# Linear attention and FFN block: key bias moved from TensorE to VectorE, keys finished as a sum on GpSimd, key tiles rescheduled

### What does this kernel compute?

```python
def feature_map(x): return jax.nn.elu(x) + 1.0
q = feature_map(x @ Wq.T + bq)
k = feature_map(x @ Wk.T + bk)
v = x @ Wv.T + bv                                   # q, k, v split into heads
KV = einsum('bhsd,bhsm->bhmd', k, v)
Z = 1.0 / (einsum('bhsd,bhd->bhs', q, k.sum(axis=2)) + 1e-06)
attn = einsum('bhsd,bhmd,bhs->bshm', q, KV, Z)
x = layernorm(x + attn @ Wo.T + bo)
h = layernorm(x) * ln1_g + ln1_b
h = gelu(h @ ternary(w1).T + b1)
h = layernorm(h) * ln2_g + ln2_b
x = layernorm(x + h @ ternary(w2).T + b2)
```

### What was edited?

In the steady halves the product of ones with the bias is gone (it stays in the prologue). VectorE adds the bias from a broadcast row while it drains the keys from PSUM into `k_sb`; ScalarE makes relu(-k), relu(k) in place and exp(-relu(-k)), and GpSimd sums the two. Key tiles 0, 1 and 2 are projected around the attention products, tile 3 behind the output projection; the last FFN row tile of half h-2, which stood between the attention products, comes behind the turned attention, the second query projection goes behind tile 3, and the state sum of tiles 2 and 3 goes behind the second FFN product column (`j == 1`). The buffer of the query exponentials is in part another one.

```diff
--- before.py
+++ after.py
@@ -159,7 +159,7 @@
         c1_parts = sb("c1_parts", [P, EC, 2], F32R)
         b1_lo = sb("b1_lo", [P, HC])
         bk_parts = sb("bk_parts", [P, E], F32R)
-        bk_last = sb("bk_last", [2, E])
+        bk_all = sb("bk_all", [P, E])
         row_sign = sb("row_sign", [2, 1])
         bv_all = sb("bv_all", [P, E])
         bo_all = sb("bo_all", [P, E])
@@ -196,7 +196,12 @@
         x_bo = sb("x_bo", [P, 2, NT, E])
         y1 = sb("y1", [P, NT, E])
         z = sb("z", [P, NT, E])
-        exp_q = z[:].rearrange("p t e -> p (t e)").rearrange("p (c s) -> p c s", c=EC)
+
+        def exp_q(h, c):
+
+            rows = z[:, 2:4] if h.n < 2 and c == 1 else attn[:, 0:2] if c == 1 else z[:, 0:2]
+            return rows.rearrange("p t e -> p (t e)")
+
         ht_hi, ht_lo = at_hi, at_lo
         g = sb("g", [P, HC, TOK])
         g_hi = sb("g_hi", [P, 2, HC, TOK], F32R)
@@ -235,6 +240,7 @@
         wkv_raw = attn[:].rearrange("p t e -> p (t e)").rearrange("p (c e) -> p c e", c=EC)
         wo_raw = y2[:, 0, 0:EC, :]
         bk_row = y2[0:2, 1, NT - 1, :]
+        bk_last = y2[0:2, 1, 1, :]
         w1_raw = g[:, 0:4, :].rearrange("p a s -> p (a s)")
         w2_raw = g[:, 4:8, :].rearrange("p a s -> p (a s)")
 
@@ -264,6 +270,8 @@
         exp_q_made = sem("exp_q_made")
         q_made = sem("q_made")
         exp_k_made = sem("exp_k_made")
+        v_taken = sem("v_taken")
+        k_made = sem("k_made")
         state_summed = sem("state_summed")
         state_step = sem("state_step")
         kv_made = sem("kv_made")
@@ -384,6 +392,11 @@
                     rows = pool.tensor_tensor(x_bo[:, h.par, t], x_bo[:, h.par, t], bo_all[:], ALU.add)
                 rows.then_inc(x_bo_made, 1)
 
+            def make_k(h, t):
+
+                pool.wait_ge(exp_k_made, h.at(NT, t + 1))
+                pool.tensor_tensor(k_sb[:, t], exp_k[:, t % 2], k_sb[:, t], ALU.add).then_inc(k_made, 1)
+
             pool.wait_ge(rows_loaded, 48)
             rows_plus_bo(Half(0))
             rows_plus_bo(Half(1))
@@ -461,7 +474,13 @@
                                        ALU.add).then_inc(x1_e_made, 1)
 
             def half(h):
+                if h.n < NH - 2:
+                    make_k(h.ahead(2), 0)
+                    make_k(h.ahead(2), 1)
                 power1(h)
+                if h.n < NH - 2:
+                    make_k(h.ahead(2), 2)
+                    make_k(h.ahead(2), 3)
                 pool.wait_ge(r1_made, h.at(4, 4))
                 if h.n >= 1:
                     power2(h.ahead(-1))
@@ -545,7 +564,7 @@
                         k += 1
                 mm.then_inc(f_filled, 1)
 
-            def project_kv(t, mu, xt_hi=xt_hi, xt_lo=xt_lo, first=False):
+            def project_kv(t, mu, xt_hi=xt_hi, xt_lo=xt_lo, first=False, bias=False):
 
                 u, bank = mu.take()
                 after(pe, m_drained, u - 1)
@@ -554,17 +573,20 @@
                     if first and w is wkv_lo:
                         pe.wait_ge(w_lo_made, 2)
                     for ec in range(EC):
-                        pe.matmul(M[bank][:], xt[:, ec, t * P:t * P + P], w[:, ec], start=(k == 0), stop=False)
+                        mm = pe.matmul(M[bank][:], xt[:, ec, t * P:t * P + P], w[:, ec], start=(k == 0),
+                                       stop=(not bias and k == 3 * EC - 1))
                         k += 1
                 if first:
                     pe.wait_ge(prep, PREP_BK)
-                pe.matmul(M[bank][:, 0:E], ones_r[:], bk_parts[:], start=False, stop=True).then_inc(m_filled, 1)
-
-            def sum_state(h, kv_drained, tiles=range(NT)):
+                if bias:
+                    mm = pe.matmul(M[bank][:, 0:E], ones_r[:], bk_parts[:], start=False, stop=True)
+                mm.then_inc(m_filled, 1)
+
+            def sum_state(h, keys_made, count, tiles=range(NT)):
 
                 if h.par == 0 and h.n >= 2 and 0 in tiles:
                     pe.wait_ge(kv_made, (h.n // 2) * 2 * EC + 2 * EC * h.lap)
-                pe.wait_ge(m_drained, kv_drained)
+                pe.wait_ge(keys_made, count)
                 for t in tiles:
                     for c in range(EC):
                         first = h.par == 0 and t == 0
@@ -678,18 +700,18 @@
             pe.wait_ge(setup_made, SETUP)
             pe.wait_ge(w_hi_made, 2)
             for t in range(NT):
-                project_kv(t, mu, first=(t == 0))
+                project_kv(t, mu, first=(t == 0), bias=True)
             pe.wait_ge(xt_made, 2)
             project_q(Half(1), 0, fu, at_hi, at_lo)
             project_q(Half(1), 1, fu, at_hi, at_lo)
             pe.wait_ge(prep, PREP_ABS)
             u, bank = tu.take()
             pe.matmul(T[bank][:, 0:2], ones[:], abs_sum[:], start=True, stop=True).then_inc(t_filled, 1)
-            sum_state(Half(0), NT)
+            sum_state(Half(0), m_drained, NT)
             for t in range(NT):
-                project_kv(t, mu, at_hi, at_lo)
-
-            sum_state(Half(1), 2 * NT)
+                project_kv(t, mu, at_hi, at_lo, bias=True)
+
+            sum_state(Half(1), m_drained, 2 * NT)
             pe.wait_ge(prep, PREP_TERN1)
             u, bank = tu.take()
             for j in range(HC):
@@ -728,45 +750,44 @@
                     project_kv(0, mu)
                 attend(h, 0, tu)
                 attend(h, 1, tu)
-                if h.n >= 2:
-                    feed_2(h.ahead(-2), NT - 1, mu)
+                if near:
+                    project_kv(1, mu)
                 attend(h, 2, tu)
                 attend(h, 3, tu)
                 attn_drained = tu.first + tu.k
                 if near:
-                    project_kv(1, mu)
-                    first_keys_drained = mu.first + mu.k
+                    project_kv(2, mu)
                 pe.wait_ge(t_drained, attn_drained)
                 for c in range(EC):
                     turn(tu, [(t, attn[:, t, c * P:c * P + P]) for t in range(NT)])
                 a_turned = tu.first + tu.k
-                if near:
-                    project_q(h.ahead(2), 1, fu)
+                if h.n >= 2:
+                    feed_2(h.ahead(-2), NT - 1, mu)
                 if late:
                     turn_gelu(h.ahead(-1), 1, 0, tu)
                 pe.wait_ge(t_drained, a_turned)
                 if h.n == 0:
                     pe.wait_ge(w_lo_made, 3)
                 project_o(tu)
+                if near:
+                    project_kv(3, mu)
                 if late:
                     for t in range(1, NT):
                         turn_gelu(h.ahead(-1), 1, t, tu)
                 if near:
-                    for t in range(2, NT):
-                        project_kv(t, mu)
-                    kv_drained = mu.first + mu.k
+                    project_q(h.ahead(2), 1, fu)
                 if h.n == 0:
                     w2_times_rows(tu)
                 if near:
-                    sum_state(h.ahead(2), first_keys_drained, range(0, 2))
+                    sum_state(h.ahead(2), k_made, h.at(NT, 2), range(0, 2))
                 h_turned = turn_z(h, tu)
                 if late:
                     feed_2(h.ahead(-1), 0, mu)
-                if near:
-                    sum_state(h.ahead(2), kv_drained, range(2, NT))
                 pe.wait_ge(t_drained, h_turned)
                 for j in range(HC):
                     feed_1(h, j, fu)
+                    if near and j == 1:
+                        sum_state(h.ahead(2), k_made, h.at(NT, NT), range(2, NT))
                     if late and j in FEED_2_AFTER:
                         feed_2(h.ahead(-1), 1 + FEED_2_AFTER.index(j), mu)
                     if h.n == 0 and j == 1:
@@ -858,18 +879,32 @@
                 u, bank = fu.take()
                 act.wait_ge(f_filled, u + 1)
                 after(act, q_made, h.ahead(-1).at(EC, c + 1))
-                act.activation(exp_q[:, c], F[bank][:], ACT.Relu, scale=-1.0,
+                act.activation(exp_q(h, c), F[bank][:], ACT.Relu, scale=-1.0,
                                bias=minus_bq[:, c:c + 1]).then_inc(relu_q_made, 1)
                 act.wait_ge(relu_q_made, h.at(EC, c + 1))
-                act.activation(exp_q[:, c], exp_q[:, c], ACT.Exp, scale=-1.0).then_inc(exp_q_made, 1)
-
-            def keys_values(h, t, mu):
+                act.activation(exp_q(h, c), exp_q(h, c), ACT.Exp, scale=-1.0).then_inc(exp_q_made, 1)
+
+            def take_values(h, t, mu):
                 u, bank = mu.take()
                 act.wait_ge(m_filled, u + 1)
                 act.activation(v_sb[:, t, :, 0:P], M[bank][:, E:2 * E].rearrange("p (c m) -> p c m", c=EC),
-                               ACT.Identity)
+                               ACT.Identity).then_inc(v_taken, 1)
+                return u
+
+            def exp_keys(h, t, u):
+
+                act.wait_ge(m_drained, u + 1)
+                after(act, k_made, h.ahead(-2).at(NT, t - 1))
```

(70 more changed lines are left out.)

### Where does the old version spend its time?

One profiled execution on the slowest core, in us unless ns is written; L12 is line 12 of the kernel. 1 busy time (PEld: TensorE's weight loads), 2 busy tenths in 40 slices (PEclk: granted clock), 3 DMA queues, 4 the chain that ended last, 5 costly groups with the idle time before them and its releaser, 6 DMA issues.

```text
span 612.3 us, 12199 instructions
## 1 busy us (share of the span) xinstructions
PE 592.9 (97%) x3898; PEld 528.2 (86%) x3898; DVE 525.3 (86%) x1342; ACT 385.2 (63%) x660; POOL 385.5 (63%) x553
## 2 busy tenths in 40 slices
PE   8899899999999999999999999999999999999986
PEld 7687798999989899998989989898998989897776
DVE  6875988878999789889898789987898888888987
ACT  6636768476676847667684775757477585704841
POOL 1504329276593957759395775939578493998483
PEclk9999999999999999999999999999999999999988
DMA  8301111102102020110202011020300102000001
GB/s 311 151 13 34 35 35 36 34 2 69 36 1 103 0 103 0 64 39 0 103 0 103 0 51 52 0 103 0 102 0 35 36 1 70 0 35 4 33 35 70
DMA packets 8673, 29.09 MB, mean 48 GB/s; under 512 B 1090, under 2 KB 1732, under 8 KB 8388
## 3 DMA queue, kind: packets, MB, share of 16 engines
q1 hardware_dynamic: 8352, 28.45, 13.1%
q10 hardware_dynamic: 292, 0.28, 0.1%
HBM read 20.33 MB, written 8.39 MB: 47 GB/s over the span
## 4 chain that ended last, share of the span: by engine, by line
PE 86%; DVE 8%; ACT 2%; issue 1%; POOL 1%; DMA 1%; POOLq 0%; DVEq 0%
PE M L643 18%; PE F L622 17%; PE M L557 13%; PE T L519 11%; PE T L598 7%; PE F L543 6%; PE state L572 5%; PE T L586 4%; PE T L530 2%; DVE g_lo L1164 1%; PE M L561 1%; DVE st L1083 1%; DVE y L1141 1%; DMA xt_raw<-in_x_turned 1%; DVE xt_lo L1186 1%
## 5 line engine op out<-in xcount | busy, mean ns | idle before, releaser
L882 ACT ACTIVATE g<-F,b_all,step 128x512 f32<-128x512 f32 x128 | 99.5, 778 | 51.6 <-PE F L622 51.1
L1164 DVE SCALAR_TENSOR_TENSOR g_lo<-g,vec,g_hi 128x512 fp32r<-128x512 f32 x128 | 114.3, 895 | 20.3 <-ACT g_hi L887 19.4
L643 PE MATMUL M<-w_t,g_hi 128*128 128x256 f32 x496 | 126.1, 291 | 1.0 <-DVE g_lo L1164 0.6
L643 PE MATMUL M<-w_t,g_lo 128*128 128x256 f32 x496 | 122.7, 283 | 0.0
L622 PE MATMUL F<-at_hi,w_t 128*128 128x512 f32 x240 | 100.2, 418 | 1.4 <-DVE at_lo L1022 0.9
L643 PEld LDWEIGHTS M<-w_t,g_hi 128*128 128x128 f32 x496 | 94.4, 190 | 3.1 <-DVE g_lo L1164 1.1
L643 PEld LDWEIGHTS M<-w_t,g_lo 128*128 128x128 f32 x496 | 94.6, 191 | 1.2
L622 PE MATMUL F<-at_lo,w_t 128*128 128x512 f32 x240 | 95.0, 396 | 0.0
L440 POOL TENSOR_TENSOR r<-var,minus_half 128x4 f32<-128x4 f32 x16 | 16.7, 1045 | 120.1 <-DVE var L1117 120.1
L1083 DVE BATCH_NORM_STATS2 st<-T 128x6 f32<-128x512 f32 x128 | 87.0, 686 | 3.1 <-PE T L519 3.1
L887 ACT ACTIVATE g_hi<-g,vec 128x512 fp32r<-128x512 f32 x128 | 89.7, 713 | 0.0
(11 more groups left out here) (190 smaller groups left out, 1460.9 us busy)
## 6 DMA issues: line engine op xcount, KB each, us to landing
x_bo<-in_x SPq DMA_DIRECT2D x16, 512.0 KB, 3.3
xt_raw<-in_x_turned SPq DMA_DIRECT2D x15, 512.0 KB, 3.9
out<-y SPq DMA_DIRECT2D x15, 512.0 KB, 2.8
g<-in_w SPq DMA_DIRECT2D x2, 1024.0 KB, 8.7
xt_raw<-in_x_turned SPq DMA_DIRECT2D x2, 256.0 KB, 3.8
attn<-in_wkv SPq DMA_DIRECT2D x1, 512.0 KB, 4.9
y<-in_wq ACTq DMA_DIRECT2D x1, 256.0 KB, 3.9
y<-in_wo SPq DMA_DIRECT2D x1, 256.0 KB, 9.1
```

Of the source, the lines that this page charges most:

```text
L643: mm = pe.matmul(rows[:, 0:E], part[:, h.par, j, t * P:t * P + P], w2_t[:, j], start=(j == 0 and part is g_hi), stop=(j == HC - 1 and part ...
L882: act.activation(g[:, j], F[bank][:], ACT.Gelu, scale=step[:, 0:1], bias=b1_all[:, j:j + 1]).then_inc(gelu_made, 1)
L1164: dve.scalar_tensor_tensor(g_lo[:, h.par, j], g[:, j], vcol("g2", j), f32(g_hi[:, h.par, j]), ALU.mult, ALU.subtract).then_inc(g_lo_made, 1)
```

### What were the times without the change?

| | |
|---|---|
| time, median of 3 | 614.78 us (614.56 to 617.46) |
| profiled execution | 614.01 us, span 612.3 us |
| granted TensorE clock | 0.995 |
| PE (TensorE matmul) busy | 592.9 us, 97% |
| PEld (weight load) | 528.2 us, 86% |
| DVE (VectorE) | 525.3 us, 86% |
| ACT (ScalarE) | 385.2 us, 63% |
| POOL (GpSimd) | 385.5 us, 63% |
| chain that ended last | PE 86%; DVE 8%; ACT 2%; issue 1%; POOL 1%; DMA 1% |

### Faster or slower?

New time over old: 1.037, so slower.

The changed kernel takes 637.39 us (median of 4, 636.84 to 640.68) against 614.67 us: the ratio is 1.037, 95% interval 1.033 to 1.041. It is slower by 22.7 us; 615.8 us was forecast, range 610 to 621. The granted TensorE clock was 0.998 in the profiled run, 0.995 before, so it doesn't explain the loss.

The account below looks back on a forecast made before the run. The prediction took TensorE to bound the steady halves: about 0.6 us of stand against 0.48 us saved gives +0.1 us a half, +1 to +2 us over 14 halves on 614.8 us. It forecast 615.8 us, range 610 to 621.

Parts of the forecast that it names:

- Only TensorE's work and its waits count; a bias product costs 0.12 us.: Steady halves: TensorE, busy 97%, bounds them; removing four bias products of 0.12 us saves 0.48 us a half, 6.7 in all.
- Extra activations and GpSimd adds cost nothing.: Key tiles: one more ScalarE activation and one more GpSimd add each; both engines wait much, so nothing on the path.
- TensorE comes early to the first FFN product and stands about 0.6 us for at_lo.: After the output projection: TensorE arrives after about 7.9 us, at_lo is complete at 8.5, a stand of about 0.6 us.
- The stretch around attention keeps enough work to cover VectorE.: Around attention: TensorE has enough work there to cover VectorE; no cost was put on it.
- GpSimd's adds beside at_lo make the stand longer: Before the first FFN product: adds stretch at_lo, query tile queues longer; stand 1.0 us a half, 622 us; slower by over 0.5%: 0.30.
- the forecast had 0.12: Each steady half: about 0.6 us of stand for at_lo against 0.48 us saved, put at +0.1 us a half.

### Why was the prediction wrong?

The main cause of the 22.7 us is the new place of two pieces of work, not the bias or the key arithmetic. VectorE makes `kv` (the matrix that attention multiplies the queries with) in the odd halves among the statistics of the FFN loop, and TensorE's state sum of key tiles 2 and 3 has left the stretch before the first FFN product, in which TensorE worked while VectorE made at_lo, the low part of the turned z rows that this product reads. With both put back and all the rest of the change kept, the kernel took 616.2 us (1.002 times the one before, 0.999 to 1.005) instead of 637.4.

- **"Only TensorE's work and its waits count; a bias product costs 0.12 us."** Right for the cost, too much for the worth. TensorE's 97% busy hid that VectorE ends close behind it. With the 56 products alone taken from the old kernel the time fell by 3.1 us, not 6.7; with both pieces put back in the new one by nothing. TensorE spent the rest in short stands of 0.1 to 0.2 us. At the largest, 0.22 us at the last FFN products of an even half with both pieces put back, it went on 0.06 us after VectorE's statistics had freed its bank; for the others such a wait is likely, but not shown.
- **"Extra activations and GpSimd adds cost nothing."** Right for the adds, in this order of work. With each add cut to one column (0.19 for 0.745 us) the kernel took 640.9 us, no less than the 637.4 of the change, and its steady halves took as long. The extra activation was not tried by itself.
- **"TensorE comes early to the first FFN product and stands about 0.6 us for at_lo."** The step held. The query tile between z and at_lo, and the state sum gone from ahead, gave 0.5 to 0.6 us a half: at_lo was done 8.3 us after the output projection, 8.5 forecast. With the state sum put back alone the wait for at_lo fell from 5.9 to 0.7 us and the time by 11.5 us, to 625.9.
- **The step that failed: the sum had no term for `kv`.** The diff moves `make_kv` from before the FFN loop to behind its fourth column, and the prediction put this move at nothing without a reason: it named only the state sum that feeds it. VectorE works its list in order. Around the old place it stood idle twice in an even half, 1.28 us for GpSimd's rows and 1.72 us for ScalarE, and in an odd half `kv`'s 2.8 us went into these gaps. In the new place no gap is left and statistics that free T banks stand right behind: 1.5 us of `kv` ahead of them held TensorE for 1.7 us, and it stood 0.7 us more at the next attention. With `kv` put back alone the kernel took 623.4 us, 14.0 less; moved alone in the old kernel it made 624.1 from 614.1. The term left out was 1.4 us in each of 7 odd halves by itself and 2.1 us beside the late state sum.
- **"The stretch around attention keeps enough work to cover VectorE."** Half right. From the first attention product to the output projection it took 7.90 us after even halves and 8.54 after odd ones, since VectorE arrived there late from the loop.
- **"GpSimd's adds beside at_lo make the stand longer", the case given for slower.** It was wrong in its mechanism: at_lo took 1.39 us (1.41 before), and the two adds nearest to it ran from 314.48 to 315.90 us, before it started at 316.25. The forecast's way to slower, 622 us, was too small as well.

The pieces sum as follows. An even half gains 0.48 us from the bias products and loses 1.1: 0.6 at at_lo, 0.2 at the transposes of z, 0.25 at the last FFN column, the rest at attention. An odd half loses 3.3: 0.5 at at_lo, 0.2 at the transposes of z, 1.7 behind `kv`, 0.2 in the four transposes that follow this wait (0.57 us for 0.35) and 0.7 at the next attention. So an even half is 0.62 us longer, where the forecast had 0.12 (the stands at the transposes of z and at the last FFN column were not in it either), and an odd one 2.2 us longer still. A pair is 3.47 us longer, seven pairs 24.3; the span grew by 23.4.

Two things stay open. With both pieces put back the changed kernel stands at 1.002 times the one before, but the old kernel without bias products at 0.996 (0.993 to 0.999). Some of what else changed (the bias on VectorE, the extra activation, GpSimd's sums, the order of key tiles and query projection) takes that gain back: the steady halves take 35.84 and 35.92 us against 35.66 and 35.74. No run separates them. And `kv`'s place costs 1.4 us with the state sum early and 2.1 with it late. The records show g_lo at 8.5 us in such an odd half against 7.1, with GpSimd adding rows at the same time (1.27 and 1.30 us for one g_lo, the low part of a hidden column, beside these adds, 0.73 at the least). That this is the whole of the 0.7 us was not tried.

The Trainium skill states in "SBUF — State Buffer", section "SBUF: two separate sides", that VectorE and GpSimd hold a shared pair of ports as an exclusive lock, also when the VectorE operation has two inputs in SBUF and the GpSimd one reads there. The trace agrees as far as that g_lo, with both inputs in SBUF, goes from 0.73 to 1.30 us beside such adds; whether a lock does it no run here shows.

### What carries over to other kernels?

When a diff moves a piece of work within an engine's list, price it at its new place: which operation stands behind it, and who waits for that. An engine 86% busy can be one step from the critical path, so work that is free in an idle gap can cost about its full length ahead of the operations that free a buffer. And where steady stages alternate, compare even and odd ones: here the difference of 2.2 us pointed at the one piece of work that only the odd halves have.

### What did the runs show of the hardware?

How long a VectorE operation takes depends on what GpSimd does beside it, and so on when it runs. In the changed kernel one g_lo of 128x512 took 0.73 to 0.75 us where GpSimd had nothing under way and 1.30 us beside its additions of rows, which themselves took 0.88 us on average, 0.78 before. `kv`'s seven operations took 2.8 us in the old place (307.29 to 310.07, beside GpSimd operations of 128x256) and 1.5 us in the new one, where GpSimd had only operations of 128x4 for most of the time. The longer 2.8 us was free there, the shorter 1.5 us was not.
